# A third score bank copied at the head, positions ahead of a shared matmul, and another order of the last adds

## The diff under test

The context of groups 6 and 7 comes in two loads, that of group 6 issued before the tokens of 4 and 5. Score 6 uses bank 4 and is the third that ScalarE copies, between shared_silu(2) and shared_silu(3). TensorE makes score(5) whole at the head, opens score 6 behind it in place of three dummy matmuls, and puts score 6's pieces between the transposes of n(0). positions(0) stands before shared_up(3). shared_down(0, 0) waits for all three copies instead of for mask 1. In the tail, group 6 takes its shared rows first and its second choice's rows after the two halves of the last group.

```diff
-    CTX_LOADS = ((0, 1), (1, 2), (2, 4), (4, 5), (5, 6), (6, 8))
+    CTX_LOADS = ((0, 1), (1, 2), (2, 4), (4, 5), (5, 6), (6, 7), (7, 8))
...
-        ps_s = [bank[0], bank[4], bank[7], bank[5], bank[0], bank[7], bank[0], bank[7]]
-        COPIED = (4, 5)
+        ps_s = [bank[0], bank[4], bank[7], bank[5], bank[0], bank[7], bank[4], bank[7]]
+        COPIED = (4, 5, 6)
...
             sp.dma_start(sw1[:, :], sw1T).then_inc(sw_in, 16)
+            load_context(5)
             load_tokens(3)
             sp.dma_start(sw2[:, :], sw2T).then_inc(sw2_in, 16)
-            load_context(5)
+            load_context(6)
             load_tokens(4)
...
             shared_silu(2)
+            copy_scores(6)
             shared_silu(3)
...
-            def add_late():
+            def add_late_shared():
                 dve.wait_ge(half_done, LATE + 1)
-                dve.wait_ge(y_loaded[1][LATE], 16)
-                dve.tensor_tensor(xres[:, group(LATE)], xres[:, group(LATE)], second_rows[LATE], ALU.add)\
-                    .then_inc(late_summed, 1)
-
-            def add_late_shared():
-                dve.wait_ge(late_summed, 1)
                 dve.wait_ge(sdown_done, LATE + 1)
                 dve.scalar_tensor_tensor(out=xres[:, group(LATE)], in0=ps_so[LATE][:, :], scalar=tanh_g[:, 1:2],
-                                         in1=xres[:, group(LATE)], op0=ALU.mult, op1=ALU.add).then_inc(out_done, 1)
+                                         in1=xres[:, group(LATE)], op0=ALU.mult, op1=ALU.add).then_inc(late_summed, 1)
+
+            def add_late():
+                dve.wait_ge(late_summed, 1)
+                dve.wait_ge(y_loaded[1][LATE], 16)
+                dve.tensor_tensor(xres[:, group(LATE)], xres[:, group(LATE)], second_rows[LATE], ALU.add).then_inc(out_done, 1)
...
-            add_late()
+            add_late_shared()
             add_last_half(0)
             add_last_half(1)
-            add_late_shared()
+            add_late()
             add_last_shared(0)
             add_last_shared(1)
...
                     if g == 0:
-                        score_tile(5, t)
+                        score_tile(6, t)
...
-                    pe.wait_ge(scores_done, 2)
+                    pe.wait_ge(scores_copied, len(COPIED))
...
             score(4)
-            start_score(5)
-            keep_warm(3)
+            score(5)
+            start_score(6)
             transpose_n(0)
...
             shared_up(2)
-            score(6)
+            positions(0)
             shared_up(3)
-            positions(0)
             score(7)
```

## The program it belongs to

```python
# first half: each token attends its own sequence, without softmax
q = layernorm(x)                                  # (64, 64, 128)
scores = tril(ctx @ ctx.T)                        # per sequence, 64 x 64
x = x + tanh(g_xattn) * (q + scores @ q)
# second half: a shared feed-forward net plus the best 2 of 8 experts
n = layernorm(x)
shared = silu(n @ shared_w1.T) @ shared_w2.T      # hidden 512
gates = softmax(top_2(n @ gate_w.T))
selected = sum over the 2 experts e: gate_e * (silu(n @ w1_e.T) @ w2_e.T)
x = x + tanh(g_ffn) * (shared + selected)
```

## Baseline

| what | value |
|---|---|
| device time, median of 3 runs | 230.14 us (230.1 to 231.26) |
| the profiled execution's own time | 230.99 us |
| its span | 229.3 us |
| TensorE / ScalarE / VectorE / GpSimd busy | 97 / 58 / 51 / 65% of the span |
| chain that ended last, by engine | TensorE 80%, GpSimd 6%, VectorE 4% |
| granted TensorE clock | 1.0 |

### Profiler output for the unedited kernel

The page is one execution under the profiler, slowest core; times in us unless marked ns, Lnnn a source line. Parts: engine busy times, 40 slices in busy tenths (PEclk is TensorE's granted clock), DMA queues, the critical chain, the costliest instruction groups (busy, mean ns, idle before and its releaser), DMA issues.

```text
span 229.3 us, 6006 instructions
## 1 busy us (share of the span) xinstructions
PE 221.8 (97%) x1734; PEld 191.5 (84%) x1734; DVE 117.8 (51%) x546; ACT 132.6 (58%) x303; POOL 148.5 (65%) x178
## 2 busy tenths in 40 slices
PE   7989999999999999999999999999999999999992
PEld 3645857776767789999999989999999999999692
DVE  6897998857874589996203210221022102565205
ACT  2657796597565555655565546545654565466610
POOL 4772775767777777777777777777644544465600
PEclk9999999999999999999999999999999999999999
DMA  6999111112135985777774276776877767998632
GB/s 244 260 409 368 37 53 40 55 52 65 55 92 168 254 278 163 197 199 195 190 209 144 70 208 205 214 238 216 242 235 223 221 182 214 292 358 302 239 106 91
DMA packets 30335, 43.47 MB, mean 190 GB/s; under 512 B 4977, under 2 KB 16497, under 8 KB 30049
## 3 DMA queue, kind: packets, MB, share of 16 engines
q1 hardware_dynamic: 25120, 32.87, 48.7%
q0 software_dynamic: 4320, 9.41, 11.2%
q10 hardware_dynamic: 864, 0.80, 1.1%
HBM read 30.45 MB, written 12.62 MB: 188 GB/s over the span
## 4 chain that ended last, share of the span: by engine, by line
PE 80%; POOL 6%; DVE 4%; issue 3%; DMA 3%; ACT 1%; SPq 1%; DVEq 0%
PE bank L1364 23%; PE bank L1343 23%; PE bank L1190 11%; PE bank L1203 10%; PE bank L1317 3%; PE bank L1137 3%; POOL expert_rows L530 3%; POOL y_rows L556 2%; PE bank L1144 2%; DMA x_ring<-expert_rows 2%; PE bank L1411 2%; PE bank L1400 1%; PE bank L1154 1%; DVE stats L763 1%; DMA expert_rows<-n,slot 1%
## 5 line engine op out<-in xcount | busy, mean ns | idle before, releaser
L556 POOL DMA_INDIRECT y_rows<-y,dest x71 | 70.3, 990 | 36.3 <-ACT y L731 25.0
L530 POOL DMA_INDIRECT expert_rows<-n,slot x64 | 63.2, 987 | 25.8 <-issue 18.3
L1364 PE MATMUL bank<-w,hT 128*128 x568 | 74.5, 275 | 0.0
L1343 PE MATMUL bank<-xT,w_ring 128*128 128x128 f32 (+1 forms) x432 | 74.2, 309 | 0.2 <-issue 0.2
L1364 PEld LDWEIGHTS bank<-w,hT 128*128 128x128 f32 x568 | 71.3, 192 | 1.6
L725 ACT ACTIVATE hT<-bank 128x512 f32<-128x512 f32 x71 | 42.4, 597 | 35.0 <-PE bank L1343 34.9
L1343 PEld LDWEIGHTS bank<-xT,w_ring 128*128 128x128 f32 x432 | 59.3, 192 | 2.2 <-issue 0.4
L1022 DVE COPY xT<-bank 128x512 f32<-128x512 f32 (+2 forms) x19 | 12.4, 652 | 73.2 <-PE bank L1317 73.2
L731 ACT ACTIVATE y<-bank,gate 128x128 f32<-128x128 f32 x71 | 26.1, 367 | 21.3 <-PE bank L1364 20.9
L1203 PEld LDWEIGHTS bank<-sw,sT 128*128 128x128 f32 x224 | 27.4, 192 | 5.3 <-issue 4.8
L1190 PE MATMUL bank<-nT,sw 128*128 128x512 f32 x56 | 28.8, 610 | 0.0
(11 more groups left out here) (154 smaller groups left out, 198.7 us busy)
## 6 DMA issues: line engine op xcount, KB each, us to landing
w_ring<-in_w1T SPq DMA_DIRECT2D x54, 256.0 KB, 3.6
x_ring<-expert_rows SPq DMA_DIRECT2D x37, 72.5 KB, 3.5
x_ring<-expert_rows SPq DMA_DIRECT2D x17, 145.0 KB, 3.7
w<-in_w2T SPq DMA_DIRECT2D x2, 1024.0 KB, 11.8
kT<-y_rows SPq DMA_DIRECT2D x8, 256.0 KB, 7.0
nT<-y_rows SPq DMA_DIRECT2D x7, 256.0 KB, 4.0
out<-xres SPq DMA_DIRECT2D x7, 256.0 KB, 3.7
xres<-in_xP SPq DMA_DIRECT2D x3, 512.0 KB, 6.7
```

Of the source, the lines that this page charges most:

```text
L530: pool.indirect_dma_start(out=x_dram[:, :], out_offset=bass.IndirectOffsetOnAxis(ap=slot[:, i, k:k + 1], axis=0), in_=n[:, i, :], in_offse ...
L556: pool.indirect_dma_start(out=y_dram[:, :], out_offset=bass.IndirectOffsetOnAxis(ap=dest[:, b:b + 1], axis=0), in_=y[:, j], in_offset=None ...
L1343: last = pe.matmul(ps_up(b)[:, j * width:(j + 1) * width], w1_ring[:, w % W_RING, c * P:(c + 1) * P], xT[:, s % X_SETS, i * P:i * P + widt ...
L1364: last = pe.matmul(ps_y(b), hidden(b, c), w2[:, ds(at + c * D, D)], start=(c == 0), stop=(c == HC - 1))
```

## On the chip

New time over old: 0.989, so faster.

The changed kernel takes 228.54 us (median of 5, 228.44 to 228.86); the kernel before, with two more runs, 230.82 (230.10 to 231.64). The ratio is 0.989, 95% interval 0.9859 to 0.992: 1.1% faster. Ratios and intervals here are computed from the undisturbed runs and are not the quotients of the medians, from which they differ by up to 0.3%. The forecast was 227.6 against the 230.14 of the three runs then known, the same ratio, though its level is 0.94 us too low. The profiled execution's own time is 228.44 us and its span 226.6, where 226.8 was forecast.

The account below looks back on a forecast made before the run. The prediction took TensorE, busy 221.8 of 229.30 us, as the bound. Head 1.4 plus tail 1.05 us, say 2.5, gave span 226.8 and median 227.6 us, 1.1% faster; range 226.8 to 229.0.

Parts of the forecast that it names:

- Score moved under the wait before 14.00: Head, TensorE: score(5) and score(6)'s opening fit in the wait ending at 14.00, taking 0.92 us out at 20.72.
- read as a serial cost: Head, context load: about 2.0 us fixed cost per DMA, paid in series, would land group 6's context near 17.
- Dummies worth nothing: Head, TensorE: the three dummy matmuls, 0.7 us inside the wait before 14.00, can go without gain or loss.
- 0.7 us kept at shared_down(0, 0): Head, TensorE: shared_down(0,0) starts at 22.9 instead of 23.61, keeping 0.7 us of the moved 0.92.
- VectorE 1.46 us earlier, waits at logits(1) and apply_scores(5) gone, 1.4 us: Head: place(0) moves from 22.88 to 21.42; TensorE's 0.20 and 0.31 us waits go; 1.4 us gained at 35.3.
- 0.5 us of waiting, which stays as it is: Third stage, TensorE's transposes at 135.51: their 0.5 us of waiting was to remain unchanged.
- Rival A: Third stage: GpSimd's scatters give back 0.4 to 1.4 us of the head's gain; about 228.6 us, chance 0.12.
- Tail 1.05 us: Tail, VectorE: only a 0.43 us add follows the last matmul, ending at 225.6 instead of 226.65.
- Span 226.8: Whole kernel: gains of 1.4 and 1.05 us, say 2.5, take the profiled span from 229.3 to 226.8.
- Carried over to the median: Span to median: 1.69 us around the span, then 0.85 from profiled execution down to median, giving 227.6 us.
- Rival B: Head: group 6's context lands late, at 16.8, and transposes start 2.9 us late; 230.5 us, chance 0.04.

Follow-up runs that it names:

- head alone: The changed kernel with the earlier kernel's add_late, add_late_shared and order of last adds: 230.15 us, ratio 0.996 to the kernel before.
- repeated run: The changed kernel itself measured again beside the other follow-ups, nothing changed: 229.05 us, ratio 0.9922 to the kernel before.
- halves of the head: Two kernels, each with one part of the head's change: positions alone (ratio 1.0002) and score alone (ratio 1.000).
- score alone: The changed kernel with positions(0) back behind shared_up(3) and the old order of last adds: 231.14 us, ratio 1.000 to the kernel before.
- positions alone: The kernel before with only positions(0) moved ahead of shared_up(3): 230.86 us, ratio 1.0002.
- tail alone: The kernel before with only the new add_late_shared, add_late and order of last adds: 229.71 us, ratio 0.9943.
- with 1 scatter ahead: The changed kernel with 1 instead of 3 second-choice scatters ahead of the blocks' results: 230.34 us, ratio 0.9971 to the kernel before.

## Looking back

### Why the prediction was right

- **Score moved under the wait before 14.00**: right. The transpose is at 14.01, and context and tokens landed at 13.4 and 15.1 as interpolated. The rule of the Trainium skill ("DMA: Bandwidth & Descriptors", "Anatomy of one DMA") read as a serial cost would have had the context near 17; this trace, 6.2 us from issue to landing in a full queue, does not bear that reading out. The fit on that page of the Trainium skill is for DMAs issued by GpSimd, and this load is issued by SP, so the trace answers only the reading that the prediction gave it.
- **Dummies worth nothing**: right to the 0.3 us by which they delay the first transpose when they are put back.
- **0.7 us kept at shared_down(0, 0)**: 0.58. The term that was short is shared_up(3): it starts at 21.17 and its successor 0.97 us later, where 0.9 was taken.
- **VectorE 1.46 us earlier, waits at logits(1) and apply_scores(5) gone, 1.4 us**: right, 1.49 and 1.38, and at apply_scores(5) the traces of the halves give 0.80 us to the removed waits and 0.39 to the moved work.
- **"0.5 us of waiting, which stays as it is"**: the step that failed as a number. The wait is 0.67 us in before when starts are compared, and in traces of one head it is 0, 0.92 or 1.04. It is no constant but the difference of two chains. The one over GpSimd and the loads varies by single scatters (0.54 us) and still more by the landing of the stage's last load (1.9 to 4.1 us after its issue). Rival A named the scatters, not the loads; head alone gained 0.9 us by its runs where its trace gained 1.36 at apply_scores(5).
- **Tail 1.05 us**: 0.94, in this execution by another end than forecast. add_last_shared(1) was to wait for the last matmul; instead the chain runs over the last rows' load, landed at 221.3, and VectorE's adds back to back. In five of the eight traces with this order it does wait for the matmul, and the distance is the same to 0.1 us either way: two chains end nearly together here too. The matmuls moved 1.99 us, the loads' issue only 1.59 (220.14 to 218.55).
- **Span 226.8**: 226.6, in part by luck. The last add ends 2.93 us earlier (226.65 to 223.72), not 2.45: the third stage gives 0.67 us that the forecast put at nothing, the tail is 0.1 short. From that add to the end of the span it takes 2.88 us instead of 2.65, which takes 0.2 back. In the execution of the repeated run, 227.3, the third stage's part is absent.
- **"Carried over to the median"**: the two terms of this step, 1.69 us around the span and 0.85 from the profiled execution down to the median, are what missed the level by 0.94 us. The first measured 1.84; the prediction let the additional load cost nothing unless something came late, and about 0.17 us of it lies outside the span. The second came from three runs of before of which two lay low, 230.1 where all later medians are 230.8 to 231.5; in the changed kernel the median lies 0.10 us above the profiled execution, not 0.85 below. Both kernels' levels are off the same way, so the ratio was not.
- **Rival B** had the right place and half its price; it left out what TensorE's clock does after a long idle.

What stays open: why the halves of the head, whose traces gain 0.8 and 0.4 us, show nothing in the runs' times, while both together show 0.9 us. For score alone the old tail and the time around the span account for it in its one trace; for positions alone no trace of an ordinary execution was taken. The varying third stage is a further reason; a share for each was not measured.

### What to carry to other kernels

Work can be moved off a busy engine into a wait only with what frees its resources: here a bank, by a copy on an engine that is idle, and a load that lands before it. When two chains meet with under a microsecond between them, price the meeting as a range from several traces, not as the one wait of one trace. And adds behind the last matmul should be ordered by when their inputs arrive.

### What the runs showed of the hardware that was not expected

An idle of 3.62 us in the head cost 5.39 us, and one of 6.06 us cost 8.95: TensorE's granted clock fell to 0.50 afterwards, for 6.7 and 5.5 us of work (from 17.3 to about 24, and from the end of the idle at 29.1 to about 34.7). Once, in the trace of tail alone, it fell with no idle over 0.51 us before it, from 17 to 20, and cost 1.64 us. That execution's mean clock is 0.993; others that were not traced have 0.987 to 0.993 and are likewise slower than the rest of their kernel (with 1 scatter ahead, three of twelve, at 232.0 to 232.5 us against 229.7 to 230.6). Most scatters by GpSimd take 0.96 us, but single ones take 1.3 to 2.0; the one at the same place of its row, at 93 to 95 us where the head is not late, took 1.48 us in four of the fourteen traces and 2.02 to 2.04 us in ten. The last of the four loads that start the third stage landed 1.9, 3.9 and 4.1 us after its issue in the three traces compared above.
